# An image-and-text transformer layer on one core: GpSimd's norm work moved behind the last head, three other moves in the order of a turn

## The edit

On GpSimd `normed(2)` stands in front of `ln2_scale`, the residual's bias moves from behind head 5 to behind head 4, and `rms_scale`, `ln1_start`, the polish and `ln1_apply` all move behind `normed(7)`. On VectorE the first reciprocal stands in front of the second maxima, `ln2_apply` moves from step 3 to step 4, and the sums of squares become a function of their own, at the end of step 4. On TensorE 26 instead of 16 projection passes stand in front of the next sequence's first scores.

```diff
--- before.py
+++ after.py
@@ -796,23 +796,22 @@
                 follows = part != "first"
                 normed(0, i)
                 normed(1, i)
+                normed(2, i)
                 if follows:
                     ln2_scale(i - 1)
-                normed(2, i)
                 normed(3, i)
+                normed(4, i)
+                residual(i)
+                normed(5, i)
+                normed(6, i)
+                normed(7, i)
                 if follows:
                     rms_scale(i - 1)
-                normed(4, i)
                 if two_follow:
                     ln1_start(i + 2)
-                    step(rs_polish(0))
-                normed(5, i)
-                residual(i)
-                normed(6, i)
-                if two_follow:
+                    step(rs_polish(0), carry=True)
                     for t in range(2):
                         ln1_apply(t)
-                normed(7, i)
                 if follows:
                     rank(i - 1)
                     scatter(i - 1)
@@ -1353,6 +1352,8 @@
                 for t in range(2):
                     last = apply(z_row[:, t, 0:D], h_mid[:, t, :], 1, t)
                 last.then_inc(z_ready, 1)
+
+            def ln2_squares(i):
                 v.wait_ge(z_ready, i + 1)
                 for t in range(2):
                     z = z_row[:, t, 0:D]
@@ -1367,8 +1368,8 @@
                 maxes(i, 0)
                 if follows:
                     last_tokens(i - 1)
+                invs(i, 0)
                 maxes(i, 1)
-                invs(i, 0)
                 if follows:
                     stat(1, h_mid, i - 1, ln2_stats)
                 for s in STEPS:
@@ -1380,7 +1381,7 @@
                         xt_low(i, part)
                     if s < HEADS + 2:
                         probs_t_l(i, s - 2)
-                    if s == 3 and follows:
+                    if s == 4 and follows:
                         ln2_apply(i - 1, isinstance(i, int) and i == 1)
                     if follows:
                         if s == 7:
@@ -1403,6 +1404,8 @@
                         v_low(i, part, s - 4)
                     if s == 4 and two_follow:
                         ln1_stat(i + 2)
+                    if s == 4 and follows:
+                        ln2_squares(i - 1)
                 if leads:
                     qk_low(i, part, "q", 0)
                 if follows:
@@ -1448,6 +1451,7 @@
             last_tokens(LAST)
             stat(1, h_mid, LAST, ln2_stats)
             ln2_apply(LAST, False)
+            ln2_squares(LAST)
             route_logits("after", LAST, LAST)
             choose_likelihood(LAST)
             choose_most(0)
@@ -1771,9 +1775,9 @@
                     pairs += [(oh, wp_h[:, j, :]), (oh, wp_l[:, j, :]), (ol, wp_h[:, j, :]), (ol1, wp_hl[:, j, :])]
                     doubled.append((ohh, wp_hl[:, j, :]))
                 if between:
-                    passes(dst[0:m, 0:D], pairs[:16], stop=False)
+                    passes(dst[0:m, 0:D], pairs[:26], stop=False)
                     between()
-                    passes(dst[0:m, 0:D], pairs[16:], start=False, stop=False)
+                    passes(dst[0:m, 0:D], pairs[26:], start=False, stop=False)
                 else:
                     passes(dst[0:m, 0:D], pairs, stop=False)
                 pe.wait_ge(o_doubled[t], i * 16 + 16)
```

## The computation

```python
h = concat([patch_embedding(x), txt])          # 32 x 165 x 192
# attention
q, k, v = split(layernorm(h) @ W_qkv + b_qkv)  # 8 heads of 192
attn = softmax(q @ k.T) / sqrt(192)            # a 165 x 165 map for each head
h = h + (attn @ v) @ W_proj + b_proj
# experts
xf = layernorm(h)
w, expert = top_k(softmax(xf @ gate_w.T), 2)   # slots in the experts' buffers by a running count
z = 2 * buf; z = z * rsqrt(mean(z * z) + 1e-6) * norm_w
y = buf + (silu(z @ w1.T) * (z @ w3.T)) @ w2.T
h = h + weighted_sum_of(y)
```

## The kernel as it stood

| What | Value |
|---|---|
| median of 3 runs | 2287.24 us (2285.39 to 2288.75) |
| profiled execution, its span | 2285.29 us, 2283.5 us |
| busy in the span: PE, DVE, ACT, POOL | 90%, 67%, 52%, 44% |
| 1000 to 1100 us, inside stage 2: PE, DVE, ACT, POOL busy | 95.02, 70.76, 56.85, 48.48 us of 100; granted clock 1.00 |
| from one `rank` on GpSimd to the next (1169.88 and 1221.11 us) | 51.23 us, one turn |
| PE's waits from 360 to 1710 us: for `probs` (L792) | 36.7 us, 80 times |
| the same: for `k_hl` (L1218), for `pt_l` (L1321) | 20.1 us, 27 times; 7.3 us, 27 times |

### One profiled run, no edit

The page is one execution under the profiler, slowest core; times in us unless marked ns, Lnnn a source line. Parts: engine busy times, 40 slices in busy tenths (PEclk is TensorE's granted clock), DMA queues, the critical chain, the costliest instruction groups (busy, mean ns, idle before and its releaser), DMA issues.

```text
span 2283.5 us, 58636 instructions
## 1 busy us (share of the span) xinstructions
PE 2061.7 (90%) x18574; PEld 1972.1 (86%) x18574; DVE 1525.3 (67%) x5261; ACT 1190.7 (52%) x3994; POOL 1011.9 (44%) x2022
## 2 busy tenths in 40 slices
PE   3578999999999999999999999999999399999997
PEld 3478999999899899999899899989898399999997
DVE  3545776776777767776777767777777366766774
ACT  2334555555555555555555555555555055555553
POOL 0121444454545444554454444554443325555555
PEclk9678999999999999999999999999999699999999
DMA  9476445444454445444544454444545224444432
GB/s 210 84 214 175 113 122 126 107 110 112 113 123 113 113 124 123 103 110 111 123 118 109 117 125 118 105 110 111 126 113 124 42 53 74 74 79 78 79 59 26
DMA packets 306781, 249.27 MB, mean 109 GB/s; under 512 B 86370, under 2 KB 299457, under 8 KB 306673
## 3 DMA queue, kind: packets, MB, share of 16 engines
q1 hardware_dynamic: 249660, 217.42, 38.6%
q0 software_dynamic: 41984, 19.26, 6.4%
q10 hardware_dynamic: 15093, 12.03, 2.0%
HBM read 121.53 MB, written 108.18 MB: 101 GB/s over the span
## 4 chain that ended last, share of the span: by engine, by line
PE 34%; issue 30%; POOL 20%; DVE 8%; ACT 4%; DMA 3%; POOLq 1%; SPq 0%; ACTq 0%; DVEq 0%
PE bank L1580 30%; POOL slot_rows L774 8%; POOL probs L792 4%; PE bank L1745 2%; ACT probs L974 2%; POOL out_rows L868 1%; DMA bias_raw<-in_L_attn_b_qkv 1%; DVE o_l L1329 1%; POOL rs L718 1%; PE bank L1880 1%; POOL tick L676 1%; DVE v_out L1226 1%; DVE neg_max L1312 1%; DMA img<-in_x 1%; POOL slot_of L764 1%
## 5 line engine op out<-in xcount | busy, mean ns | idle before, releaser
L792 POOL TENSOR_TENSOR probs<-probs,row_inv 83x330 f32<-83x330 f32 x256 | 187.5, 733 | 370.2 <-DVE row_inv L1316 365.6
L974 ACT ACTIVATE probs<-bank,neg_max 83x165 f32<-83x165 f32 x512 | 197.8, 391 | 276.5 <-DVE neg_max L1312 276.2
L1580 PE MATMUL bank<-pt_h,v_h 83*128 83x168 f32 (+1 forms) x1024 | 275.3, 271 | 0.0
L1580 PE MATMUL bank<-pt_l,v_h 83*128 83x168 f32 (+1 forms) x1024 | 264.9, 260 | 0.0
L1580 PE MATMUL bank<-pt_h,v_l 83*128 83x168 f32 (+1 forms) x1024 | 263.5, 260 | 0.0
L868 POOL DMA_INDIRECT out_rows<-y_out,token_i x128 | 205.5, 1606 | 86.6 <-issue 74.8
L774 POOL DMA_INDIRECT slot_rows<-z_row,slot_i x128 | 220.4, 1722 | 40.3 <-issue 37.3
L1580 PE MATMUL bank<-xt_l,wq_hb 128*128 128x166 f32 x768 | 212.6, 277 | 0.0
L1580 PE MATMUL bank<-xt_h,wq_h 128*128 128x166 f32 x768 | 211.0, 275 | 0.6 <-DVE o_l L1330 0.6
L1580 PE MATMUL bank<-xt_l,wq_h 128*128 128x166 f32 x768 | 211.1, 275 | 0.0
L1580 PE MATMUL bank<-xt_h,wq_l 128*128 128x166 f32 x768 | 210.8, 274 | 0.0
(11 more groups left out here) (248 smaller groups left out, 7981.1 us busy)
## 6 DMA issues: line engine op xcount, KB each, us to landing
v_rows<-v_out SPq DMA_DIRECT2D x128, 288.0 KB, 2.6
v_h<-v_rows SPq DMA_DIRECT2D x128, 288.0 KB, 4.0
v_l<-v_rows SPq DMA_DIRECT2D x128, 288.0 KB, 5.5
v_rows<-v_out SPq DMA_DIRECT2D x128, 240.0 KB, 3.1
q_h<-q_h SPq DMA_DIRECT2D x32, 330.0 KB, 3.5
slot_rows<-empty_row ACTq DMA_DIRECT2D x8, 1313.0 KB
zs_in<-slot_rows SPq DMA_DIRECT2D x32, 328.2 KB
up_raw<-in_L_ffn_w SPq DMA_DIRECT2D x8, 768.0 KB, 6.3
```

Of the source, the lines that this page charges most:

```text
L792: nc.gpsimd.tensor_tensor(p, p, row_inv[:, g, :].unsqueeze(2).to_broadcast([T0, 2, S]), ALU.mult).then_inc(probs_ready, 1)
L974: last = nc.scalar.activation(probs[:, g % 3, t, 0:S], src[:, t, 0:S], ACT.Exp, bias=neg_max[:, g, t:t + 1], accum_out=row_sum[:, g, t:t + 1])
L1580: last = nc.tensor.matmul(dst, lhs, rhs, start=start and n == 0, stop=stop and n == len(pairs) - 1)
```

## A guess before measuring

TensorE was taken to set the pace in stage 2, working some 95 of 100 us. Terms 0.75 + 0.48 + 0.57 - 0.35 - 0.05 = 1.4 us over 31 turns, 43 us, gave 2244 us, range 2225 to 2264.

## On the chip

The edit cost 1.6% of the run time.

The change made the kernel slower: 2324.28 us, the median of 4 runs (2316.90 to 2336.03), against 2287.91 us; the ratio is 1.0155 with a 95% interval of 1.0128 to 1.0182.

The account below looks back on a forecast made before the run.

Parts of the forecast that it names:

- Ten more passes fill the wait for the last low part of k: TensorE, start of a stage 2 turn: ten passes moved before the next first scores take 0.89 us, filling the 0.75 us wait.
- The first reciprocal in front of the second maxima closes the wait for head 0's map: VectorE, turn's start: the reciprocal comes well over 1 us earlier, so TensorE's 0.48 us wait for head 0's map closes.
- Head 2's multiplication in front of the layer norm's root frees 0.57 us: GpSimd: head 2's multiplication no longer stands behind the inverse root, so TensorE's 0.57 us wait for head 2's map goes.
- About 0.35 us comes back where heads 0 and 1 crowd VectorE: Turn's start: VectorE's maxima, statistics and low parts crowd, so TensorE's 0.27 us wait before head 1 grows to about 0.6 us.
- Step 4's added work on VectorE holds back head 4's map: VectorE, step 4: layer norm, statistics and squares together may delay head 4's map by 0.1 to 0.3 us; summed as 0.05 us.
- GpSimd's moved work falls into an idle stretch: GpSimd, in a turn: the work moved there lands in nearly 13 us of idle time.
- The clock stays at its full level: TensorE in stage 2: the prediction has it working some 95 of 100 us at the full granted clock.
- The strongest way to the other side: VectorE, step 4: added work delays maxima and reciprocals of heads 4 and 5 by 2 us a turn, for about 2306 us.

## Review

### Why the prediction was wrong

The prediction said 2244 us, and the kernel took 2324.28 us. **The main cause:** the change brings VectorE to the statistics of sequence i + 2 (`ln1_stat`, in step 4) before the load of that sequence's tokens (`h_in`) has landed. VectorE waits 1.5 us for it in a turn on average (0.4 to 2.6 us), TensorE waits up to 2.7 us for head 4's map behind it, and in 21 of 28 turns TensorE's granted clock then falls from 2.4 to 1.2 GHz for part of the turn. With that load alone moved forward in its queue, and all else of the change kept, the kernel took 2226.91 us (0.9720 of the time before), with the clock at 1.00; with the load left and its reader moved one step later instead, 2225.64 us, the clock again at 1.00.

Point by point:

- *Ten more passes fill the wait for the last low part of k, 0.75 us.* Right: the wait is gone in every turn.
- *The first reciprocal in front of the second maxima closes the wait for head 0's map, 0.48 us.* Right: TensorE no longer waits there. With the ten passes and the reciprocal moved and nothing else, the kernel took 2265.05 us, 0.9888 of the time before, and most turns 50.3 instead of 51.23 us.
- *Head 2's multiplication in front of the layer norm's root frees 0.57 us.* Right: TensorE no longer waits there.
- *About 0.35 us comes back where heads 0 and 1 crowd VectorE.* Too gloomy: the wait in front of head 1 went from 0.27 to 0.33 us. The mechanism, undisturbed, is worth 51.23 - 49.24 = 1.99 us a turn, 62 us over 31 turns, and not the 1.4 us and 43 us of the sum. TensorE's visible waits account for 1.74 us of it; the rest of 0.25 us was not followed up.
- *Step 4's added work on VectorE holds back head 4's map by 0.1 to 0.3 us, put into the sum at 0.05 us.* This is the step that failed. It counted what VectorE has to do there and not what it reads. The work itself cost TensorE no wait once the load was in time; the load cost it 0.5 to 2.7 us a turn. In the kernel before, the load's issue and its reader on VectorE stood so in one turn:

```profile
1189.65 0.88 SPq L389 DMA_DIRECT2D h_in<-h_rows  x2
...
1196.36 0.60 DVE L1232 BATCH_NORM_STATS2 stats<-h_in 83x6 f32<-83x192 f32 x2
```

The two DMAs of the load landed by 1194.7 us, so the lead in that turn was 1.7 us; in the 26 turns from 360 to 1710 us it was 0.2 to 2.1 us, 1.4 us on average. From the issue to the time at which VectorE was free for the statistics it took 6.7 us on average before and 3.9 us after: 2.9 us of earlier arrival against a lead of 1.4 us, so some 1.5 us of waiting, and 1.6 us measured in those turns. In the timelines of the two kernels the earlier arrival is made up of the gain itself, VectorE's wait for the layer norm's root (0.79 us in step 3) and the squares; the last two stood in front of the statistics in the kernel before. With the two moves at the turn's start alone VectorE waited in 8 turns of 26, 4.3 us in all: the lead was then nearly spent.
- *GpSimd's moved work falls into an idle stretch of nearly 13 us.* Right: its wait in front of `rank` shrank from 13.0 to 6.0 us on average, and no wait of TensorE came from it.
- *The clock stays at its full level.* This was taken for granted, because it was 1.00 all through stage 2. It was the larger part of the loss. Turns that kept 1.00 took 50.56 us on average in the kernel after, still less than 51.23; all turns together took 52.95. So the wait itself cost about 1.3 us a turn (50.56 - 49.24) and the clock about 2.4 us (52.95 - 50.56; a few tenths of it are the longer waits for the load that a slow turn leaves to the next). A run that kept the late load but gave TensorE 16 passes without use ahead of head 4's map took 2277.46 us, 47 us less than without them, with the clock at 1.00 in 27 of 28 turns: added work paid for itself. The wait alone would have left the change a small gain (0.9946 in that run); the clock made it a loss.
- *The strongest way to the other side.* This was step 4's work making heads 4 and 5 late by 2 us a turn, for 2306 us. It named the right place, and head 4's map did come late, by 1.6 us on average, but it had the wrong cause, too much work, and no price for the clock.

The Trainium skill bears on this in "TensorE: Matmul & The Clock Gate", section "HAM oscillation — how this bites in real kernels": a wait for a DMA in a matmul loop can put TensorE back to the lower clock in every round, and the slow work behind it then costs time on top of the wait. The trace agrees, with shorter waits than in the page's example: 0.50 from 386 to 394 us behind 1.98 us of waiting for data that hung on a load, and in that stretch the passes of the scores started 0.14 us apart (388.89, 389.03, ...) where in the kernel before they started 0.08 us apart.

The wait needs no other part of the change to be followed by a fall. With only the load moved later in the kernel before, VectorE waited for it in 4 of 28 turns, and in one of them the clock fell, behind a wait of TensorE of 0.52 us for head 4's map. In that kernel, in the kernel before, and in the ones with the load in front, with its reader later and with the two moves at the turn's start, the 128 turns without a wait for the load all kept 1.00. What stays open is why some waits were followed by a fall and others were not. A wait of 1.2 us in every turn of the kernel before, which that run was to produce, was not reached, because the load then landed faster (2.6 instead of 4.9 us).

### What to carry to other kernels

A reorder that takes waits out brings each engine sooner to everything it reads: before it is priced, list the loads that an engine reads in the stretch, and compare the lead of each (landing to first use) with the time to be gained; here 1.4 us of lead stood against 2.9 us. A wait of TensorE can have a second price, the clock of the work behind it, so that an unexpected slowdown is first read from the granted clock by turn and the idle time ahead of each fall. Here it paid to issue a load that had nothing to wait for ahead of the loads in its queue that must wait for a store.

### What the runs showed of the hardware

- Idle stretches of TensorE far below a turn's length were enough for a fall: 1.98 us at 382 us was followed by some 10 us at 0.50, and 0.52 us at 436.6 us, with only the load moved later in the kernel before, by some 3 us at 0.50. But the size of one wait did not decide it: in the kernel before TensorE waited 0.57 and 0.75 us in every turn at 1.00, and in the kernel after, in the turn from 889.37 us VectorE waited 1.83 us for the load and the clock stayed at 1.00, in the one from 730.34 us it waited 1.12 us and the clock was 0.97.
- Cutting such a stretch with work kept the clock up: up to 1.95 us idle (1.0 us on average), 16 passes, then the real work, at 1.00 in all but one of 28 turns.
- A DMA's time to land changed with its place in the queue: the same load took 4.9 us right behind the loads of V and 2.6 us when it was issued last of the group (medians); why is not shown.
